# Column addresses read 16 at a time, eight output addresses at once, and a counted wait in the add

**Profile.** The page is one execution under the profiler, slowest core; times in us unless marked ns, Lnnn a source line. Parts: engine busy times, 40 slices in busy tenths (PEclk is TensorE's granted clock), DMA queues, the critical chain, the costliest instruction groups (busy, mean ns, idle before and its releaser), DMA issues. The chain is left out here.

```text
span 3041.1 us, 104930 instructions
## 1 busy us (share of the span) xinstructions
PE 2045.3 (67%) x12778; PEld 1871.2 (62%) x12778; DVE 1934.6 (64%) x11477; ACT 1790.9 (59%) x12594; POOL 2215.0 (73%) x2338
## 2 busy tenths in 40 slices
PE   7777777777776566665665666666666666666666
PEld 5676766667666456555665655646556655656656
DVE  6566666666655366666666666646666666666665
ACT  2266666676654266666666666636666666666654
POOL 6777777777777577777777777747777777777772
PEclk9689898998978777777777777787777777777778
DMA  3112111111111311111111111121111111111132
GB/s 105 50 55 56 56 55 56 56 56 56 56 55 54 87 55 56 56 56 55 56 56 56 56 55 56 55 82 56 56 55 56 56 56 56 56 55 56 56 97 62
DMA packets 114558, 180.83 MB, mean 59 GB/s; under 512 B 43542, under 2 KB 73616, under 8 KB 113856
## 3 DMA queue, kind: packets, MB, share of 16 engines
q0 software_dynamic: 74336, 152.39, 17.6%
q1 hardware_dynamic: 39252, 21.65, 2.5%
q10 hardware_dynamic: 268, 0.07, 0.0%
HBM read 164.33 MB, written 9.60 MB: 57 GB/s over the span
## 5 line engine op out<-in xcount | busy, mean ns | idle before, releaser
L489 POOL DMA_INDIRECT ring<-node_table,src_t x1536 | 1452.6, 946 | 524.4 <-issue 343.4
L991 ACT COPY act_cols<-h_t 128x1 f32 x11520 | 1225.4, 187 | 511.1 <-issue 483.5
L1293 PE MATMUL ps_a<-onehot,ring 128*128 128x128 f32 x4992 | 872.2, 329 | 898.1 <-PEq L306 833.4
L1293 PEld LDWEIGHTS ps_a<-onehot,ring 128*128 128x128 f32 x4992 | 756.3, 232 | 975.1 <-issue 905.7
L711 DVE TENSOR_SCALAR onehot<-iota,key,weight 128x128 f32<-128x128 f32 x2496 | 888.9, 370 | 350.7 <-DVEq L306 344.4
L735 DVE COPY dve_cols<-h_t 128x1 f32 x5632 | 675.1, 154 | 519.9 <-issue 285.4
L489 POOL DMA_INDIRECT ring<-in_x,src_t x787 | 759.3, 965 | 251.4 <-issue 180.2
L1309 PE MATMUL ps_o<-sums,w_rel 128*128 128x128 f32 x4944 | 899.6, 359 | 7.8 <-PEq L306 7.8
L1309 PEld LDWEIGHTS ps_o<-sums,w_rel 128*128 128x128 f32 x4944 | 882.9, 276 | 11.3 <-issue 10.3
L1020 ACT COPY sums<-ps_a 128x512 f32<-128x512 f32 x624 | 365.8, 586 | 454.3 <-ACTq L306 422.0
L722 DVE TENSOR_TENSOR out_t<-out_t,ps_o 128x16 f32 x2496 | 439.2, 176 | 44.7 <-DVEq L306 26.8
(11 more groups left out here) (157 smaller groups left out, 609.7 us busy)
## 6 DMA issues: line engine op xcount, KB each, us to landing
ring<-node_table SPq DMA_DIRECT2D x3328, 0.5 KB
ring<-in_x SPq DMA_DIRECT2D x1664, 0.5 KB
ring<-node_table,src_t POOLq DMA_INDIRECT x1536
ring<-in_x,src_t POOLq DMA_INDIRECT x787
node_table<-ring SPq DMA_DIRECT2D x24, 256.0 KB
out_rows<-ring SPq DMA_DIRECT2D x12, 256.0 KB
w_rel<-in_L_gnn_Ws SPq DMA_DIRECT2D x3, 512.0 KB, 3.5
act_row_idx<-in_src ACTq DMA_DIRECT2D x90, 0.5 KB
```

The costliest lines, as they stand in the source:

```text
L489: nc.gpsimd.indirect_dma_start(out=ring[:, q % G, t, :], out_offset=None, in_=source, in_offset=bass.IndirectOffsetOnAxis(ap=src_t[:, q * ...
L991: ins = nc.scalar.copy(act_cols[:, b, e + j:e + j + 1], h_t[:, bass.ds(node[j], 1)])
L1293: ins = nc.tensor.matmul(ps_a[b][:, t * KEYS:(t + 1) * KEYS], ring[:, q % G, t, :], onehot[:, b, t, :], start=True, stop=True)
```

**Old kernel.**

| | us |
|---|---|
| median of 3 runs | 3041.75 (3039.16 to 3044.95) |
| the profiled execution, its own time | 3042.93 |
| its span | 3041.1 |
| GpSimd busy | 2215.0 (73%) |
| TensorE matmul busy | 2045.3 (67%) |
| VectorE busy | 1934.6 (64%) |
| ScalarE busy | 1790.9 (59%) |

**Computes.**

```python
def _rgcn_layer(x, src, dst, edge_type, W, W_root, b):
    n = x.shape[0]
    out = x @ W_root + b
    x_src = x[src]
    for r in range(R):                      # R = 8
        mask = (edge_type == r).astype(x.dtype)
        agg = jax.ops.segment_sum(x_src * mask[:, None], dst, num_segments=n)
        cnt = jax.ops.segment_sum(mask, dst, num_segments=n)
        mean = agg / jnp.maximum(cnt, 1.0)[:, None]
        out = out + mean @ W[r]
    return out
...
h = x
for i in range(3):
    h = _rgcn_layer(h, src, dst, edge_type, Ws[i], W_roots[i], bs[i])
    if i < 2:
        h = jax.nn.relu(h)
return _layernorm(x + h)
```

**Change tried.** ScalarE and VectorE read the numbers of 16 columns into registers at once instead of 8, and work out all 16 addresses before the first copy. The copies of a tile are spread over its groups one by one instead of in eights. `COLUMNS` goes from 8 and 6 steps to 6 and 5 on ScalarE, and from 24 and 11 to 16 and 9 on VectorE. VectorE reads the output addresses of eight tiles at once, every second group, and works them out at once. The add to `out_t` waits for a count of the adds before it (`added` rises by one with each add and is set back once a layer) instead of taking and giving back a credit.

```diff
@@ -36,10 +36,11 @@
 NQ = NT // GT
 FREES = 2
 LOADS = 8
+READS = {"act": 16, "dve": 16}
 SYNC_TILES = (13, 13)
-COLUMNS = {"act": (GT - 2, (8, 6)), "dve": (GT - 3, (24, 11))}
+COLUMNS = {"act": (GT - 2, (6, 5)), "dve": (GT - 3, (16, 9))}
 TURN, LAND, USE = 2, 4, 8
-TURN_1, LAND_1, USE_1 = 3, 5, 9
+TURN_1, LAND_1, USE_1 = 4, 6, 10
 WIN = 16
 KEYS = R * WIN
 BN = 8
@@ -74,12 +75,17 @@
     found = []
     while steps:
         first = len(found) * steps
-        at = [first + k * steps * LOADS // P for k in range(P // LOADS)]
+        at = [first + k for k in range(steps)]
         use = at[-1] + (USE_1 if who == "dve" and kind == 0 else USE)
         if use >= NQ - 1:
             break
         found.append((use * GT + t, at))
     return found
+
+
+def columns_in(at, k):
+
+    return range(-(-k * P // len(at)), -(-(k + 1) * P // len(at)))
 
 
 def owners(kind):
@@ -313,6 +319,14 @@
         def load_passes(eng):
             return load_value(eng, passes[0:1, 0:1], 1, BUCKETS + 1, "a span of nodes over the window")[0]
 
+        def columns_at(eng, numbers):
+
+            nodes = load_value(eng, numbers, 0, N - 1, "the graph's edges join its nodes")
+            found = [h_t[:, bass.ds(node, 1)] for node in nodes]
+            for column in found:
+                eng.lower_ap(column)
+            return found
+
         def load_bases(eng, start, n):
 
             return load_value(eng, base_k[0:1, bass.ds(start, n)], 0, N, "the chip clamps them to N")
@@ -714,26 +728,29 @@
                 if t + 1 == GT:
                     ins.then_inc(oh_full[b], 1)
 
-            def add_out(start, q, t):
-
-                b, at = out_bank(q), (q % 2 * GT + t) * WIN
-                here = out_t[:, bass.ds(start[t], WIN)]
-                take(dve, added)
+            def add_out(windows, q, t):
+
+                b, at, before = out_bank(q), (q % 2 * GT + t) * WIN, q * GT + t
+                here = windows[t]
+                if before:
+                    dve.wait_ge(added, before)
                 nc.vector.tensor_tensor(here, here, ps_o[b][:, at:at + WIN], ALU.add).then_inc(added, 1)
 
-            def copy_columns(n, e):
-
-                b = n % 2
-                if e == 0:
-                    dve.reg_add(idx_of[b], idx_of[b], 16)
-                    dve.wait_ge(dve_idx_in[b], dve.snap(idx_of[b]))
-                    dve.sem_inc(dve_step, 1)
-                    take(dve, dve_step)
-                node = load_value(dve, dve_row_idx[0:1, b, e:e + LOADS], 0, N - 1,
-                                  "the graph's edges join its nodes")
-                for j in range(LOADS):
-                    ins = nc.vector.tensor_copy(dve_cols[:, b, e + j:e + j + 1], h_t[:, bass.ds(node[j], 1)])
-                if e + LOADS == P:
+            sources = []
+
+            def copy_columns(n, columns):
+
+                b, reads = n % 2, READS["dve"]
+                for e in columns:
+                    if e == 0:
+                        dve.reg_add(idx_of[b], idx_of[b], 16)
+                        dve.wait_ge(dve_idx_in[b], dve.snap(idx_of[b]))
+                        dve.sem_inc(dve_step, 1)
+                        take(dve, dve_step)
+                    if e % reads == 0:
+                        sources[:] = columns_at(dve, dve_row_idx[0:1, b, e:e + reads])
+                    ins = nc.vector.tensor_copy(dve_cols[:, b, e:e + 1], sources[e % reads])
+                if e == P - 1:
                     ins.then_inc(dve_cols_ready, 1)
 
             def land_columns(n, tile):
@@ -744,6 +761,8 @@
             idx_of = [dve.alloc_register(f"dve_idx_done{b}") for b in range(2)]
             for reg in idx_of:
                 dve.reg_mov(reg, 0)
+
+            windows = []
 
             def slot(q, look):
 
@@ -757,7 +776,11 @@
                         lo, hi, r = STARTS[group], (STARTS + [NQ])[group + 1], group % 2
                         which_bucket(lo, hi)
                 if 2 <= q < NQ + 2:
-                    start = load_bases(dve, (q - 2) * GT, GT)
+                    if q % 2 == 0:
+                        windows[:] = [out_t[:, bass.ds(start, WIN)] for start in load_bases(dve, (q - 2) * GT, 2 * GT)]
+                        for window in windows:
+                            dve.lower_ap(window)
+                    here = windows[q % 2 * GT:(q % 2 + 1) * GT]
                     if q % 2 == 0 or q - 2 == NQ - 1:
 
                         take(dve, o_full[out_bank(q - 2)])
@@ -769,7 +792,7 @@
                     if q + 2 < NQ:
                         weigh(q + 2, t)
                     if q >= 2:
-                        add_out(start, q - 2, t)
+                        add_out(here, q - 2, t)
                     if look and t == 1:
                         for n, (tile, at) in enumerate(column_tiles("dve", 0)):
                             if at[-1] + LAND_1 == q:
@@ -790,12 +813,11 @@
                     take(dve, weights_step)
                 if q >= 2 and (q % 2 == 1 or q - 2 == NQ - 2):
 
-                    dve.wait_ge(added, 1)
+                    dve.wait_ge(added, (q - 1) * GT)
                     dve.sem_inc(o_free[out_bank(q - 2)], 1)
                 for n, (tile, at) in enumerate(column_tiles("dve", 0 if look else 1)):
-                    for k in range(P // LOADS):
-                        if at[k] == q:
-                            copy_columns(n, k * LOADS)
+                    if q in at:
+                        copy_columns(n, columns_in(at, at.index(q)))
                     if not look and at[-1] + LAND == q:
                         land_columns(n, tile)
 
@@ -832,14 +854,13 @@
                     for q in range(NQ + 2):
                         slot(q, look)
 
-                    dve.wait_ge(added, 1)
+                    dve.wait_ge(added, NT)
+                    dve.sem_inc(added, -NT)
                     for s in sums_ready:
                         dve.sem_inc(s, 1)
                     if look:
                         take(dve, windows_free)
                     next_windows(look)
-
-            dve.sem_inc(added, 1)
 
             take(dve, first_ready)
             for layer in range(L - 1):
@@ -978,18 +999,20 @@
                 act.dma_start(dve_row_idx[0:1, b, :], src[tile * P:(tile + 1) * P].rearrange("(o e) -> o e", o=1))\
                    .then_inc(dve_idx_in[b], 16)
 
-            def copy_columns(n, e):
-
-                b = n % 2
-                if e == 0:
-                    act.wait_ge(act_idx_in[b], act.snap(idx_of[b]))
-                    act.sem_inc(act_step, 1)
-                    take(act, act_step)
-                node = load_value(act, act_row_idx[0:1, b, e:e + LOADS], 0, N - 1,
-                                  "the graph's edges join its nodes")
-                for j in range(LOADS):
-                    ins = nc.scalar.copy(act_cols[:, b, e + j:e + j + 1], h_t[:, bass.ds(node[j], 1)])
-                if e + LOADS == P:
+            sources = []
+
+            def copy_columns(n, columns):
+
+                b, reads = n % 2, READS["act"]
+                for e in columns:
+                    if e == 0:
+                        act.wait_ge(act_idx_in[b], act.snap(idx_of[b]))
+                        act.sem_inc(act_step, 1)
+                        take(act, act_step)
+                    if e % reads == 0:
+                        sources[:] = columns_at(act, act_row_idx[0:1, b, e:e + reads])
+                    ins = nc.scalar.copy(act_cols[:, b, e:e + 1], sources[e % reads])
+                if e == P - 1:
                     ins.then_inc(act_cols_ready, 1)
 
             def land_columns(n, tile, kind):
```

**After the run.** The edit hardly moved the run time (+0.16%).

The changed kernel takes 3045.96 us (3039.49 to 3051.02) against 3040.99 us of the kernel before in the same series: ratio 1.0016, 95% interval 1.001 to 1.0022. It is slower by about 5 us; 3004 us, about 38 us less than before, had been forecast. Its profiled execution spans 3043.8 us, that of before 3041.1.

A forecast was written before the change was run, and what follows sets the result against it. GpSimd's back-to-back gathers were taken to bound the kernel: 33 fewer at 1.25 us take 41 us off 3041.75 us, giving 3001; with a few microseconds of the gain lost, 3004 us was predicted, range 2993 to 3055.

The forecast's parts named there:

- GpSimd sets the pace: Whole kernel before the change: GpSimd gathers tiles back to back, about 1.25 us per tile, and the other engines have idle time.
- The sum for the gathers: GpSimd, all three layers: 33 gathers fewer at 1.25 us each take 41 us off 3041.75 us.
- Both just keep up: ScalarE and VectorE meet about 4.54 us per group of four tiles, at 4.03 and about 3.9 us; few microseconds lost.
- the one for ScalarE in layers 2 and 3: ScalarE's time per group: 25.6 columns with one idle stretch per 16, plus 0.59 us for the eviction, 4.03 us.
- The idle time before the copies is a read's latency, paid half as often: ScalarE and VectorE column copies: most of the gap (0.47 us per 8 columns on ScalarE) is read latency, paid half as often.
- The other side: Layers 2 and 3: gap is work per column; ScalarE or VectorE sets about 4.9 us per group, about 3090 us; slower 0.18.

**Why the prediction was wrong.**

The forecast was 3004 us and faster; the kernel takes 3046 and is slower by 5 us.

- **"GpSimd sets the pace": true for layers 2 and 3, false for most of layer 1.** This is the step that failed. I read that GpSimd's gathers follow each other every 1.25 us without a break, in a stretch of layer 2, and took the whole kernel to be set by them. But an engine that works ahead into a ring looks just as busy while others set the end: in 300 to 1000 us, layer 1, its longest wait for a place in the ring was 0.3 us in the kernel before and in the changed one alike. In layer 1 the sums begin at 140 us, 119 us behind the gathers, because the counts of edges come first. The ring is deep enough (26 groups) that GpSimd doesn't notice. Whether the layer ends with the gathers depends on whether the other engines work that lag off, the time by which a group's eviction trails its last gather. The kernel before did, at 4.1 to 4.2 us per group, and met the gathers between groups 150 and 175. The changed kernel runs at 4.5 to 4.6 us up to group 175, still trails by 60 us at the last group, and ends the layer at 1058.1 us instead of 1018.6.
- **The cause is ScalarE's larger share of columns in layer 1**, 21.3 instead of 16 per group, and no other part of the change. With ScalarE's step count in layer 1 alone put back to 8, the kernel took 3003.8 us, 42 us less than the changed one. With VectorE's alone put back it took 3046.1, no less. With ScalarE's 6 steps kept but half as many copies made (each of two neighbouring columns, so half of them are the wrong node's), it took 2994.1, and layer 1 ended 4.5 us after its last gather, at 1003.6 us.
- **The sum for the gathers: right for two layers.** Ten gathers fewer at 1.25 us are 12.5 us for each of layers 2 and 3. They gave 19.3 and 15.8. Nearly all the rest is the lag, which the old code had let grow to about 20 us there (10 at the last eviction) and the new code holds at 4: with the new code and all the old step counts those layers gave 5.4 and 2.8 us. In layer 1 the 13 gathers fewer were forecast to give 16 us; in their place stand 39.5 us of loss.
- **"Both just keep up": right in layers 2 and 3 and wrong in layer 1, since I held every layer against 4.54 us per group.** That is the pace that the gathers allow; layers 2 and 3 of the changed kernel ran at 4.53. Layer 1 has to go faster than its gathers. They end at 998 us and an eviction trails its last gather by about 4 us when nothing else holds it up, so from the first eviction at 140 us to 1002 us there are 862 us for 207 groups, 4.16 us each. ScalarE's terms leave nothing for its waits: 21.3 columns at (339.3 + 119.6) / 3329 = 0.138 us, 0.58 for the eviction and 0.58 for the copy of the turned one-hot that only layer 1 has are 4.1 us, and 0.57 us of waiting for the turned one-hots come on top (these sums overlap somewhat; the groups came 4.5 us apart). The page of the kernel before had the 0.58 us of the one-hot; no sum was made for layer 1, and the one for ScalarE in layers 2 and 3 has no such term.
- **"The idle time before the copies is a read's latency, paid half as often": wrong.** A read costs by the number of its values: 8 numbers took 546 ns and 16 took 1020 on ScalarE, 597 and 1099 on VectorE. With the new code and the old step counts, a column fell from 0.154 to 0.148 us on ScalarE, where 0.134 was forecast, and its idle time per column stayed at 0.047 to 0.046. On VectorE a column fell from 0.211 to 0.177, but by closer copies (busy time 0.120 to 0.074) and not by less idle time before them (0.091 to 0.103): in the middle of layer 2 of the changed kernel 1.7 to 1.9 us stand before a run of its copies, against 0.59 us before 8. That both engines still kept up in layers 2 and 3 was in part luck: ScalarE's column was forecast too cheap, at 0.148 us its sum there is 25.6 x 0.148 + 0.59 = 4.4 us, and the margin to 4.54 was just wide enough.
- **The other side was seen in the wrong place.** I had named ScalarE or VectorE setting the pace of layers 2 and 3 if the gap is work per column and not per read, 3090 us. That number doesn't follow from its own rates: 4.9 in place of 4.6 us for 416 groups, less 16 us in layer 1, makes about 3150. The danger was real: the kernel before with the new step counts took 3338 us, its groups in layers 2 and 3 coming 5.2 us apart. The gap did turn out to be mostly work per column; that the new code's groups still came 4.53 us apart there is what averts it.

What stays open: in layer 1 of the changed kernel ScalarE, whose copies the halving shows to hold up the layer, still waits 88.9 us in 700 for TensorE's turned one-hots. So it is not busy throughout; the engines may hold one another in a loop there, which isn't shown, and how much of the 0.57 us per group a different order would give back wasn't tried. Nor were the reads of 16, the eight output addresses and the counted wait taken apart by runs of their own, or ScalarE and VectorE in the kernel that took 3338 us.

**What to carry to other kernels.**

A producer that never pauses sets the end of a stage only if its consumers are close behind it: compare, by group, when the producer ends with when the consumer starts, over the whole stage, before its saving is counted. Where the consumers start late, the stage needs them to be faster than the producer, and work moved onto them comes out of that reserve. A share of work that suits one stage should be set for each stage alone; here ScalarE's 5 steps in layers 2 and 3 with 8 in layer 1 made 3003.8 us out of 3046. And a gap before a batch of work isn't a cost per batch until the batch has been made larger: here a read of twice the numbers took nearly twice the time.

**What the runs showed of the hardware.**

A read of numbers from SBUF into registers took longer the more numbers it read. On VectorE 4 took 345 ns, 8 took 597 and 16 took 1099 (medians), about 63 ns for each further number; on ScalarE 8 took 546 ns and 16 took 1020, about 59 ns.

Copies of one column with a register instruction before each, as in the kernel before, ran about 115 ns apart on VectorE (8 in 0.96 us, the last one 0.154). With the addresses worked out ahead in a block, they ran about 61 ns apart. The register instructions of VectorE's copies, in the kernel before and in the changed one: one of 46 ns for each of 5632 copies, and six of mostly 93 ns for each read of 16.

```profile
L735 DVEq FUSED_REGOPS  x5632: 46/46/53, 147.8 to 2974.4; - x195
```

```profile
L327 DVEq FUSED_REGOPS  x2688: 53/93/117, 148.5 to 2963.2; - x192
```

VectorE of the changed kernel, by the timeline:

```profile
1500.01 0.94 DVE L752 COPY dve_cols<-h_t 128x1 f32 x14
...
1506.04 1.00 DVE L752 COPY dve_cols<-h_t 128x1 f32 x15 [1.92 <-issue]
...
1510.41 0.93 DVE L752 COPY dve_cols<-h_t 128x1 f32 x13 [1.72 <-issue]
```

The Trainium skill, page "Perfetto Trace Analysis", section "DVE / Act Engine Instruction (TENSOR_ADD, Activation, etc)", says that a wait queue and an execution FIFO stand between the sequencer and these engines, so that the sequencer goes on once it has pushed an instruction. The trace agrees with a sequencer that feeds the copies: they came closer together (115 to 61 ns) when the register instructions between them were moved ahead, and idle time of 1.7 to 1.9 us now stands before a run of them, against 0.59 us before 8 copies. On ScalarE the distance stayed at about 93 ns in both kernels (8 copies in 0.84 us before, 16 in 1.58 us after), so there the block brought little.

A copy of two neighbouring columns took ScalarE 189 ns and one of a single column 188. The same section of the Trainium skill's page "Perfetto Trace Analysis" says that each such instruction on SBUF carries a fixed cost that weighs most for small operands; these two numbers agree with it.
